# First tiles reordered, two maxima placed later, and the mean and variance of x1 made by ScalarE

## What was changed

Four things change. VectorE's BN_STATS and BN_AGGREGATE of x1 give way to a sum and a squared sum on ScalarE, with small steps on GpSimd. The maxima `widest_mid` and `widest_in` stand behind four knock-outs more. The first tile is worked in two halves of four heads, with loads, keys and scores split to match. Work on weights and keys of the first stages moves. Cut to its core (`weights`, `weights_sum`, `values` and `diagonals` keep their operations, except for place and bank):

```diff
+        def key_bank(n):
+            return [ps_m[:, :], ps_o[:, :], ps_a[:, 0], ps_a[:, 1]][n]
+        def score_ps(t, g):
+            return ps_a if t == 0 and g == 1 else ps_s
 # sync: order of the first loads
-            load_w(0, 0)
-            sp.dma_start(xs[:, 0:2], ...)      # then ctx_main and ctx_rem of both batches, w1, w2
+            sp.dma_start(wt[:, 0, 0:HG], w_rows[0, 0][:, 0:HG]).then_inc(w_first, 16)
+            sp.dma_start(xs[:, 0:1], x_rows[:, 0:1]).then_inc(x_loaded[0], 16)
+            sp.dma_start(ctx_main[:, 0], ctx_in[0, 0:P]).then_inc(ctx_loaded[0], 16)
+            sp.dma_start(ctx_rem[:, 0], ctx_in[0, P:S2]).then_inc(ctx_loaded[0], 16)
+            sp.dma_start(wt[:, 0, HG:H], w_rows[0, 0][:, HG:H]).then_inc(w_loaded[0], 16)
+            sp.dma_start(xs[:, 1:2], x_rows[:, 1:2]).then_inc(x_loaded[1], 16)
             sp.dma_start(wstage[0], w1.rearrange("(c p) d -> p c d", p=P)).then_inc(w1_loaded, 16)
...
 # gpsimd
+            def mean_root_mid(t):
+                pool.wait_ge(xsum2_done, t + 1)
+                pool.tensor_tensor(nmean2[:], xsum2[:], mean_col[:], ALU.mult).then_inc(nmean2_done, 1)
+                pool.wait_ge(nmean2_done, t + 1)
+                pool.tensor_tensor(nmean_root2[:], nmean2[:], root_col[:], ALU.mult).then_inc(nroot2_done, 1)
+            def make_rstd_mid(t):
+                pool.wait_ge(rstd_in[2], t + 1)
+                pool.tensor_tensor(vareps[:, 2:3], var2[:] if t < NT - 1 else mv[:, 2, 1:2], eps_col[:], ...)
+                pool.tensor_tensor(rstd[:, 2:3], vareps[:, 2:3], mhalf_col[:], ALU.pow).then_inc(rstd_done[2], 1)
+            def make_shift_mid(t):
+                pool.tensor_tensor(mshift[:, 2:3], nmean2[:], rstd[:, 2:3], ALU.mult).then_inc(shift_done[2], 1)
...
                 if live(t):
-                    make_rstd(t, 2)
-                    make_shift(t, 2)
+                    mean_root_mid(t)
+                    make_rstd_mid(t)
+                    make_shift_mid(t)
                     scale_diagonal(t)
 # tensor
+                if i == 1:
+                    weights_sum(1)
+                    pe.wait_ge(wT_copied, 2)
+                    keys_turn(2)
+                    keys_turn(3)
+                if i == 2:
+                    weights_turn(1)
 # scalar
+            def mid_sum(t):
+                act.wait_ge(x1_done, t + 1)
+                act.activation(scratch[:], xs[:, t], ACT.Copy, accum_out=xsum2[:]).then_inc(xsum2_done, 1)
+            def mid_variance(t):
+                act.wait_ge(nroot2_done, t + 1)
+                act.wait_ge(xsum2_done, t + 1)
+                act.wait_ge(rstd_in[0], min(t + 3, NT))
+                act.activation(scratch[:], xs[:, t], ACT.Square, scale=D ** -0.5, bias=nmean_root2[:],
+                               accum_out=var2[:]).then_inc(rstd_in[2], 1)
...
+                if i == 0:
+                    front_waits(1)
+                    front_sum(1)
+                    weights_abs(0)
+                    front_variance(1)
+                    gate()
+                    front_norm(1)
+                    weights_ratio(0)
+                    copy_qT(1)
+                    weights_round(0)
+                    mask(0, 0, 0)
+                    exps(0, 0, 0)
+                    exps(0, 0, 1)
...
+                if i == 1:
+                    weights_sign(0)
+                if i == 2:
+                    weights_ratio(1)
                 if live(t):
                     copy_exT(t, 1)
...
+                if i == 2:
+                    weights_round(1)
+                    copy_keys(2)
+                    copy_keys(3)
...
                 if live(s):
                     quantise_z(s, u)
+                if live(t):
+                    mid_sum(t)
+                if live(s):
                     copy_ziT(s)
                 if live(t):
+                    mid_variance(t)
                     normalise(t)
                 if live(s):
                     scale_output(s, u)
                 if live(t):
                     quantise_x(t)
                     copy_xiT(t)
+                if i == 2:
+                    weights_copy(1)
 # vector
+                if i == 0:
+                    lo, hi = range(HG), range(HG, H)
+                    dve.wait_ge(w_first, 16)
+                    for r in range(TOP_ROUNDS):
+                        largest(r, u, lo)
+                        knock_out(r, u, lo)
+                    dve.wait_ge(w_loaded[0], 16)
...
                 largest(2, u, range(6, 8))
+                knock_out(2, u, range(0, 4))
                 if live(s):
                     a = widest_mid(s)
-                knock_out(2, u, range(0, 1))
+                knock_out(2, u, range(4, 5))
                 if live(s):
                     a, _ = scales_mid(u, a)
-                knock_out(2, u, range(1, 2))
+                knock_out(2, u, range(5, 6))
                 if live(s):
                     inverse_mid(u, a)
-                knock_out(2, u, range(2, 8))
-                a = result_stats(t)
-                largest(3, u, range(0, 1))
-                spread(2, a)
-                largest(3, u, range(1, 8))
+                knock_out(2, u, range(6, 8))
+                largest(3, u, range(H))
+                knock_out(3, u, range(0, 4))
                 a = widest_in(t)
-                knock_out(3, u, range(0, 1))
+                knock_out(3, u, range(4, 5))
                 a = scales_in(t, a)
-                knock_out(3, u, range(1, 2))
+                knock_out(3, u, range(5, 6))
                 inverse_in(a)
-                knock_out(3, u, range(2, 8))
+                knock_out(3, u, range(6, 8))
```

More of the change, by code:

```diff
@@ L97, in gated_block @@
         var0 = sb("var0", [P, 1])
+        xsum2 = sb("xsum2", [P, 1])
+        nmean2 = sb("nmean2", [P, 1])
+        nmean_root2 = sb("nmean_root2", [P, 1])
+        var2 = sb("var2", [P, 1])
         nshift = sb("nshift", [P, 1])
@@ L197, in gated_block @@
         w_loaded = [sem("w_loaded0"), sem("w_loaded1")]
-        head_loaded = sem("head_loaded")
-        x_loaded = sem("x_loaded")
-        ctx_loaded = sem("ctx_loaded")
+        w_first = sem("w_first")
+        x_loaded = [sem(f"x_loaded{k}") for k in range(4)]
+        ctx_loaded = [sem(f"ctx_loaded{b}") for b in range(B)]
         vrem_loaded = sem("vrem_loaded")
@@ L236, in gated_block @@
         xsum_done = sem("xsum_done")
+        xsum2_done = sem("xsum2_done")
+        nmean2_done = sem("nmean2_done")
+        nroot2_done = sem("nroot2_done")
         nmean_done = sem("nmean_done")
@@ L340, in _ @@
             load_w(1, 1)
-            sp.dma_start(xs[:, 2:NT], x_rows[:, 2:NT]).then_inc(x_loaded, 16)
             sp.wait_ge(pool_step, 1 + 2 * HG)
             for b in range(B):
+                if b:
+                    sp.dma_start(ctx_main[:, b], ctx_in[b, 0:P]).then_inc(ctx_loaded[b], 16)
+                    sp.dma_start(ctx_rem[:, b], ctx_in[b, P:S2]).then_inc(ctx_loaded[b], 16)
                 for j in range(HG):
@@ L348, in _ @@
                                  ).then_inc(vrem_loaded, 16)
+            sp.dma_start(xs[:, 2:4], x_rows[:, 2:4]).then_inc(x_loaded[2], 16)
+            for c in range(DC):
+                sp.dma_start(wstage[1][:, 4 * c:4 * c + 4], w2[c * P:c * P + P].rearrange("p (q m) -> p q m", m=D)
+                             ).then_inc(w2_loaded, 16)
             sp.wait_ge(cb_zero, 1)
@@ L411, in make_rstd @@
                                    ALU.pow).then_inc(rstd_done[k], 1)
+            def mean_root_mid(t):
[5 more added lines that the diff above has]
+                pool.wait_ge(rstd_in[2], t + 1)
+                pool.tensor_tensor(vareps[:, 2:3], var2[:] if t < NT - 1 else mv[:, 2, 1:2], eps_col[:],
+                                   ALU.add).then_inc(rstd_eps[2], 1)
+                pool.wait_ge(rstd_eps[2], t + 1)
+                pool.tensor_tensor(rstd[:, 2:3], vareps[:, 2:3], mhalf_col[:], ALU.pow).then_inc(rstd_done[2], 1)
+            def make_shift_mid(t):
+                pool.wait_ge(rstd_done[2], t + 1)
+                pool.tensor_tensor(mshift[:, 2:3], nmean2[:], rstd[:, 2:3], ALU.mult).then_inc(shift_done[2], 1)
             def make_shift(t, k):
@@ L488, in parameters @@
             def parameters():
[L490 to L493, removed]
                 pool.wait_ge(gains_ready, 1)
@@ L500, in parameters, with values @@
                 add_beta(1)
+            def values(b):
+                pool.wait_ge(ctx_loaded[b], 32)
+                pool.tensor_copy(vmain[:, b, :, 0:DH],
+                                 ctx_main[:, b].rearrange("p (h d) -> p h d", h=H)).then_inc(vmain_done, 1)
             def diagonals(c):
@@ L534, in one @@
                     diagonals(i - 1)
+                if i == -1:
+                    values(0)
                 if i == 0:
                     parameters()
+                if i == 1:
+                    values(1)
                 if live(t):
```

(126 more changed lines are left out.)

18 lines of the change are left out of this document (6 added, 12 removed).

## The computation

```python
q = layernorm(x)
probs = softmax(einsum('bhqd,bhkd->bhqk', heads(q), heads(ctx)))
rank = argsort(argsort(-fside, axis=-1), axis=-1)
probs = probs * (rank < 32)
probs = probs / (sum(probs) + 1e-5)
att = einsum('bhqk,bhkd->bhqd', probs, heads(ctx))
x1 = x + tanh(g0) * (layernorm(att) * gamma + beta)
xn = layernorm(x1)                        # mean and variance of x1
h = bit_linear(xn, w1)                    # rows quantised by max|xn| / 127, ternary weights
h = depthwise_conv1d(h, conv_w, conv_b)   # 3 taps along the sequence
out = x1 + tanh(g1) * bit_linear(silu(h), w2)
```

## Baseline

| what | value |
|---|---|
| time, median of 3 runs | 417.95 us (417.65 to 418.5) |
| the profiled execution: time, span | 417.95 us, 416.2 us |
| busy: DVE, PE, ACT, POOL | 86%, 72%, 66%, 55% of the span |
| starts of stages 1, 2, 3, 4 (first negmax of each on DVE) | 28.39, 56.78, 83.79, 105.49 us |
| stages 3 to 14, length | 21.5 to 21.7 us in seven, 22.8 to 23.3 in five |
| DVE busy in 0 to 100 us | 73 us |
| granted TensorE clock in 40:50, 50:60, 60:80, 80:100 us | 0.65, 0.50, 0.67, 0.73 |
| GpSimd from the start of vareps to rstd to mshift, and to ScalarE's xn | 0.27, 0.64 and 0.30 us |
| ScalarE's row sum of 128x256: activation, read of the accumulator | 0.41, 0.19 us |

### One profiled run, no edit

One profiled execution on the slowest core, in us unless ns is written; L12 is line 12 of the kernel. 1 busy time (PEld: TensorE's weight loads), 2 busy tenths in 40 slices (PEclk: granted clock), 3 DMA queues, 4 the chain that ended last, 5 costly groups with the idle time before them and its releaser, 6 DMA issues. The chain is left out here.

```text
span 416.2 us, 8077 instructions
## 1 busy us (share of the span) xinstructions
PE 298.4 (72%) x2228; PEld 251.9 (61%) x2228; DVE 356.0 (86%) x1838; ACT 273.5 (66%) x630; POOL 227.8 (55%) x376
## 2 busy tenths in 40 slices
PE   1355453487787879696968797887878796948894
PEld 1134343376675758484857586775757584947783
DVE  4958588498999998999899998989999989974674
ACT  3777568573958576878677776858686777563234
POOL 6235755455566766675557564666767665615100
PEclk9999558569999989999899989699999899986899
DMA  8950020020202020203011020202030200000001
GB/s 261 247 142 1 1 62 0 1 62 1 63 0 63 1 76 0 75 1 76 2 34 40 11 66 2 75 1 75 1 76 0 76 15 2 14 0 0 15 14 38
DMA packets 26683, 17.56 MB, mean 42 GB/s; under 512 B 3544, under 2 KB 26636, under 8 KB 26639
## 3 DMA queue, kind: packets, MB, share of 16 engines
q1 hardware_dynamic: 26639, 17.05, 15.3%
HBM read 14.95 MB, written 2.10 MB: 41 GB/s over the span
## 5 line engine op out<-in xcount | busy, mean ns | idle before, releaser
L1181 DVE MATCH_REPLACE8 wk<-top,wk 128x154 f32<-128x154 f32 x384 | 112.1, 303 | 0.0
L1175 DVE MAX8 top<-wk 128x8 f32<-128x154 f32 x384 | 92.7, 301 | 0.0
L662 PE MATMUL ps_a<-hid,diag 128*128 128x128 f32 x648 | 88.5, 286 | 0.0
L662 PEld LDWEIGHTS ps_a<-hid,diag 128*128 128x128 f32 x648 | 82.2, 194 | 1.2 <-issue 0.2
L598 PE MATMUL ps_s<-kbd,qT 128*128 128x308 f32 x128 | 53.8, 556 | 21.3 <-ACT ex L901 14.2
L598 PEld LDWEIGHTS ps_s<-kbd,qT 128*128 128x128 f32 x128 | 27.5, 238 | 34.9 <-ACT ex L901 19.3
L901 ACT ACTIVATE ex<-ps_s,negmax 128x154 f32<-128x154 f32 x128 | 48.0, 400 | 0.0
L460 POOL TENSOR_TENSOR z<-th,yrow 128x1024 f32<-128x1024 f32 x13 | 30.7, 2363 | 24.9 <-ACT th L980 24.9
L1181 DVE MATCH_REPLACE8 wk<-top,wt 128x154 f32<-128x154 f32 x128 | 37.1, 303 | 0.0
L617 PE MATMUL ps_b<-ident,ex 128*128 128x128 f32 x124 | 23.7, 324 | 17.3 <-POOL ex L436 16.6
L444 POOL TENSOR_TENSOR hid<-hraw,dqrow 128x1024 f32<-128x1024 f32 x15 | 35.5, 2365 | 0.7 <-ACT dqrow L1021 0.7
(11 more groups left out here) (161 smaller groups left out, 678.8 us busy)
## 6 DMA issues: line engine op xcount, KB each, us to landing
wt<-in_fside_Bx8xSxS_dram SPq DMA_DIRECT2D x16, 616.0 KB, 4.5
out_dram<-res SPq DMA_DIRECT2D x16, 128.0 KB, 4.4
xs<-in_x_dram SPq DMA_DIRECT2D x1, 1792.0 KB, 9.3
hid<-in_L_ffn_w_dram SPq DMA_DIRECT2D x1, 1024.0 KB, 7.4
hid<-in_L_ffn_w_dram SPq DMA_DIRECT2D x2, 512.0 KB, 8.4
xs<-in_x_dram SPq DMA_DIRECT2D x1, 256.0 KB, 5.1
ctx_main<-in_ctx_dram SPq DMA_DIRECT2D x1, 256.0 KB
gam<-in_L_xattn_gamma_dram SPq DMA_DIRECT2D x1, 128.0 KB, 5.8
```

Source lines behind the costliest of these rows:

```text
L662: mm = pe.matmul(y_ps(s)[:, c], diag[:, c, k], hid[:, c, ds(col + k, P)], start=False, stop=(k == 2))
L1175: found[h] = step(dve.max(top8[:, h], src[:, u, h]))
L1181: ins = dve.match_replace(wk[:, u, h], top8[:, h], src[:, u, h], KNOCKED)
```

## A guess before measuring

The prediction took VectorE to bound the kernel. From 417.95 us it added 18.8 us for some 12 longer steady stages and took off 4.5 us for the first tiles, giving 432 us, between 422 and 438.

## On the chip

New time over old: 1.0903, so slower.

The changed kernel took 458.82 us, the median of five runs (457.2 to 466.41), against 418.5 us for the kernel before, measured beside it. The ratio is 1.0903, with a 95% interval of 1.0817 to 1.0988; ratios here are taken over fast runs alone, those within 1.5% of the quickest, and are not the quotient of the medians (1.0963 here). The profiled execution took 465.55 us (span 463.7 us), at a mean granted TensorE clock of 0.79; three of the other runs had 0.83 to 0.84 and took 457 to 459 us. So this trace overstates the loss by some 7 us: the spans differ by 47.5 us and the medians by 40.3 us.

The account below looks back on a forecast made before the run.

Parts of the forecast that it names:

- VectorE waits at the end of the chain: Steady stage, before the maximum of xn: VectorE waits 2.35 us, as xn starts 2.7 us after ziT instead of 1.14.
- The later place of the maximum: Steady stage: four knock-outs instead of eight remain behind the maximum of xn, so xi, xiT and the masks move 1.16 us later.
- the case in which dips would vanish: Strongest way to a faster kernel: start saves 15 us, five lower-clock stages become normal (6.5 us), giving 415.3 us; faster: chance 0.08.
- The first tiles gain 4.5 us: First tiles: fewer VectorE waits before 83.79 us gain about 7 us, less 2 to 3 taken back, leaving 4 to 5.
- The second weight copy: First tiles: this copy, now just before the masks, takes back 2 to 3 us of the roughly 7 us gained there.
- Twelve stages of +1.57 us (18.8 us): Steady part: each stage grows from 21.48 to 23.05 us, in some 12 stages +18.8 us.
- The drain nearly unchanged: End of the kernel: the drain takes nearly the same time as before, with no term in the sum.

## Looking back

### Why the kernel is slower, and what the prediction got right and wrong

The forecast was 432 us (422 to 438), slower with a chance of 0.89. The direction was right. The time was missed by 27 us.

**The main cause** is the longer chain from x1 to xn through ScalarE and GpSimd, directly and through TensorE's clock. The sums on ScalarE alone, put into the kernel before, took 459.9 us, ratio 1.0967 (1.0871 to 1.1062): as much as the whole loss. With only the statistics put back on VectorE, the changed kernel fell from 458.8 to 436 us, its median of four, with one run at 424.35 us. The chain works in two ways of about the same size.

*VectorE waits at the end of the chain; this was predicted.* The change takes 0.41 us a stage off VectorE, but the squared sum stands behind the ziT copy on ScalarE, and xn starts 2.70 us after that copy instead of 1.14. (ScalarE idles 0.81 us in front of the ziT copy, and GpSimd's step that the squared sum needs ends 0.25 us before that copy starts; the squared sum in front of the copy was not tried.) The later place of the maximum moves the masks, and all that follows them, 1.16 us. The prediction had VectorE wait 2.35 us for xn and the stage grow from 21.48 to 23.05 us. With the clock held up by added transposes on TensorE, VectorE waited 2.38 us in the changed kernel, the stages were 23.06 us and the time 436.4 us. Every link of that sum was right.

*TensorE's clock falls in the wait; this was not predicted.* This is the step that failed: the prediction took the new stage at full clock, put no term for dips of the clock into its sum, and used the clock only for the case in which dips would vanish. Longer waits on the chain are also waits of TensorE. In the changed kernel it idled 2.02 us before xi, against 0.46 us in the stage before the change that starts at 304.63 us. The granted clock then fell to 0.50 of full speed, 1.2 GHz, for some 7 us, right where the next stage's scores and transposes are on the chain: four score matmuls took 2.42 us instead of 1.20. The stage became 24.7 us, every fourth 28.3 us, where the low clock lasted some 17 us. In the trace of the changed kernel, whose run was 7 us above the median, stages 4 to 14 took 282.5 us. Eleven of 23.06 us would be 253.7, so the dips cost 28.8 us, against 7.3 us before (243.6 less eleven of 21.48). Twenty-two added transposes a stage brought the clock to 1.00 in stages 5 to 14 and the time from 458.8 to 436.4 us, so 22.4 us of the changed kernel's time are dips. As the kernel before has 7.3 us of them too, and 1.7 us were left in stage 4, about 17 us of the 40.3 us lost are the clock's. The page "TensorE: Matmul & The Clock Gate" of the Trainium skill (section "What's actually happening") says that "the default state is throttled, and activity releases the throttle". The traces bear out the second half, by the stages of 23.06 us at a clock of 1.00 behind added activity. The first half no trace here shows: the profile of the kernel before has 1.00 already in its first 10 us, in which TensorE was busy for 1.82 us.

**The first tiles gain 4.5 us: wrong in sign.** Stage 4 started at 111.31 us instead of 105.49, 5.8 us later. A kernel with the reordered first tiles alone had stage 3 at 81.27 us, 2.5 us sooner, and stage 4 at 110.53, 5 us later. The second weight copy, in front of the masks, was put at 2 to 3 us. It took 5.3 us: ScalarE waited 3.36 us for the weight transposes, then copied for 1.94 us. TensorE was also at half clock for much of the start (0.50 from 80 to 100 us, before 0.73). This kernel's time was no different from before, ratio 1.0027 (0.9971 to 1.0084). Where the 5 us went again is not settled: its runs spread from 420.5 to 429.9 us with clocks of 0.85 to 0.93, and the trace is of one of 428 us, which did not win them back. The sums delay the start as well: alone, they moved the start of stage 4 to 112.88 us, since the first of them stands behind the weight copies.

**Twelve stages of +1.57 us (18.8 us): right.** Eleven of them are 17.3 us. With the clock held up, the steady part grew by 11.7 us (255.3 against 243.6): the 17.3 us, and a dip of 1.7 us in stage 4, less the 7.3 us of dips that the kernel before has.

**The drain nearly unchanged: nearly right,** 69.9 against 67.1 us in the trace of the changed kernel and 67.2 us with the clock held up.

**The sum, put right:** 418.5 + 17.3 (chain, 11 stages) + 22.4 (clock, against held up) + 7 (start, 112.7 against 105.5 us with it held up) - 7.3 + 1.7 (dips before, and the one left) = 459.6, against 458.8 us. This is an account and no second measurement, since the 22.4 us are themselves the difference to the kernel with the clock held up. Of the 27 us missed, about 17 are the clock and about 11.5 the start (7 later instead of 4.5 sooner), less 1.6 for the stage that was counted too many.

**The parts do not add up.** The sums alone cost 39 us on the kernel before; the reordered first tiles with them 28 us (450.1 us, where the kernel before took 422.2); the later maxima on top bring it back to 458.8. The start is one reason: it came to stage 4 by 7.4 us later with the sums alone, 5.0 with the first tiles alone, and 6.2 with both. The other is how many stages dip, which varies from run to run. The kernel with sums and first tiles took 447.0 to 458.6 us, and its trace is of the slowest run; stage for stage it is as slow from stage 4 on as the sums alone (277.9 us both). So no trace shows what made its other runs faster; their clocks were 0.84 to 0.86, those of the sums alone 0.81 to 0.82. The later maxima and first tiles without the sums took 424.35 us once and 436 to 439 us three times, with stages of 21.7 us and dipped ones of up to 26.9 us. What decides whether a stage dips long, short or not at all was not tried.

### What to carry to other kernels

An engine relieved of 0.4 us gains nothing if the work goes on through two other engines in front of its next wait: count the hand-offs from the last input to the next wait, not the busy time. When a forecast adds idle time to a chain that TensorE is part of, price the stage a second time with the matmuls behind that wait at half speed, and look for which of them are on the chain. A test for it is cheap: add throw-away matmuls into the gap, and see whether the stage falls to its length at full clock.

### What the hardware showed that was not expected

Gaps as short as these let the clock fall. In the changed kernel TensorE waited 2.02 us for xi, and within 3 us behind that wait the clock went to 0.50, in every stage from the fourth on. In the three stages of 28.3 us it fell 0.3 us behind the wait and stayed low for 17 us; in the others it fell 1.1 to 2.7 us behind it and stayed low for some 7 us. Shorter waits decide nothing by themselves: before the change, the stage at 148.45 us dipped behind waits of 0.44, 0.48, 1.05 and 0.82 us, and the next one, at 171.30 us, kept the full clock behind 0.42, 0.48, 1.05 and 0.82 us. Ten added transposes (1.26 us) removed the dip from every second stage only; with 22 it was gone from ten stages in a row. And more work on an engine made the kernel faster: TensorE executed 22 more transposes a stage, and the time fell by 22.4 us.
